# Top-64 attention on one core: the threshold is picked on another engine, the candidate runs interleave, and the order of each section changes

**Profile.** One profiled execution on the slowest core, in us unless ns is written; L12 is line 12 of the kernel. 1 busy time (PEld: TensorE's weight loads), 2 busy tenths in 40 slices (PEclk: granted clock), 3 DMA queues, 4 the chain that ended last, 5 costly groups with the idle time before them and its releaser, 6 DMA issues. The chain is left out here.

```text
span 1696.1 us, 32155 instructions
## 1 busy us (share of the span) xinstructions
PE 1463.6 (86%) x9017; PEld 838.3 (49%) x9056; DVE 1306.9 (77%) x4239; ACT 1137.6 (67%) x2357; POOL 546.3 (32%) x1220
## 2 busy tenths in 40 slices
PE   5699999989977897997489929999999999999976
PEld 2345455549843443443145515555555555555554
DVE  5688888852354565554899969999999999999961
ACT  3177777756513423333789929999999999999953
POOL 3056665523372540000222303323323322332320
PEclk8599999999957998998599959999999999999977
DMA  6601110013211220003312202122122212212000
GB/s 175 192 26 37 36 34 26 23 31 114 97 48 50 94 93 13 0 1 78 75 26 63 63 2 63 33 63 63 38 56 62 49 45 62 62 32 70 8 26 13
DMA packets 58130, 90.83 MB, mean 54 GB/s; under 512 B 12807, under 2 KB 29073, under 8 KB 57809
## 3 DMA queue, kind: packets, MB, share of 16 engines
q1 hardware_dynamic: 55954, 85.23, 18.8%
q0 software_dynamic: 2048, 4.20, 0.8%
HBM read 55.84 MB, written 25.03 MB: 48 GB/s over the span
## 5 line engine op out<-in xcount | busy, mean ns | idle before, releaser
L1649 PE MATMUL a_ps_o<-a_kT,a_v 128*65 128x512 f32 (+3 forms) x768 | 296.7, 496 | 11.6 <-DVE g_x L2067 10.2
L1603 PE MATMUL a_ps_s<-a_k,a_q 64*128 64x128 f32 (+6 forms) x960 | 206.6, 492 | 56.6 <-DVE a_sc L1936 47.7
L1631 PE MATMUL a_ps_t<-g_ident,a_sc 128*128 128x128 f32 x1152 | 230.0, 283 | 1.6 <-ACT a_short L1821 1.6
L1821 ACT ACTIVATE a_short<-a_sc,a_cutoff 128x128 bf16<-128x128 f32 (+7 forms) x256 | 182.7, 762 | 54.9 <-DVE a_cutoff L2046 54.9
L1936 DVE TENSOR_SCALAR_CACHE_REDUCE a_sc<-a_ps_s,g_search 128x1024 f32<-128x1024 f32 (+7 forms) x256 | 206.6, 808 | 12.3 <-PE a_ps_s L1605 12.0
L749 DVE TENSOR_REDUCE a_top<-a_ps_row 128x1 f32<-128x512 f32 (+3 forms) x384 | 196.3, 553 | 25.5 <-PE a_ps_row L587 20.5
L1946 DVE SCALAR_TENSOR_TENSOR a_below<-a_sc,a_centre,a_side 128x640 f32<-128x640 f32 (+7 forms) x256 | 208.1, 815 | 9.8 <-POOL a_centre L1750 8.7
L1633 PE MATMUL a_ps_t<-a_minus,a_short 128*128 128x128 bf16 x1152 | 215.5, 223 | 0.0
L1811 ACT ACTIVATE a_trash<-a_sc,a_search 128x1024 bf16<-128x1024 f32 (+7 forms) x256 | 195.7, 766 | 28.7 <-DVE a_sc L1936 27.7
L713 ACT ACTIVATE a_prob<-a_ps_col 128x1024 f32<-128x1024 f32 (+7 forms) x256 | 159.2, 650 | 72.7 <-PE a_ps_col L600 69.6
L1830 ACT ACTIVATE a_kT<-a_ps_t 128x512 f32<-128x512 f32 x288 | 169.8, 590 | 56.8 <-PE a_ps_t L1633 56.1
(11 more groups left out here) (275 smaller groups left out, 2770.6 us busy)
## 6 DMA issues: line engine op xcount, KB each, us to landing
a_q<-q1turned SPq DMA_DIRECT2D x64, 256.0 KB, 4.6
a_k<-k1turned SPq DMA_DIRECT2D x64, 256.0 KB, 5.0
a_v<-g_v SPq DMA_DIRECT2D x32, 260.0 KB, 5.1
q1turned<-p_full SPq DMA_DIRECT2D x32, 256.0 KB, 2.0
stack<-p_parts SPq DMA_DIRECT2D x12, 256.0 KB, 3.7
stack<-ls_parts SPq DMA_DIRECT2D x12, 256.0 KB, 4.0
le_q<-stack SPq DMA_DIRECT2D x32, 96.0 KB, 2.1
le_k<-stack SPq DMA_DIRECT2D x32, 96.0 KB, 2.1
```

The costliest lines, as they stand in the source:

```text
L1603: pe.matmul(ps_s[:, j % 2, b, 0:half], q[rows, a.p, i * P:width], k[rows, a.p, b * half:(b + 1) * half], start=True, stop=True)
L1631: pe.matmul(out, sc[:, a.slot, OFF[i] + c * P:OFF[i] + (c + 1) * P], g.ident[:, :], is_transpose=True, start=True, stop=False)
L1649: m = pe.matmul(ps_o[0:VW1, lo // HALF, (lo % HALF) * P:CH], v[:, a.p, c, :], kT[:, (a.p + x) % 2, at * P:to * P], start=(c == 0), stop=(c ...
L1821: act.activation(short[:, cols(i)], sc[:, a.slot, cols(i)], ACT.Relu, scale=-STEEP, bias=cutoff[:, a.p, i:i + 1]).then_inc(gated, 1)
```

**Starting point.**

| | us |
|---|---|
| time before, median of 3 runs | 1695.43 (1692.1 to 1697.37) |
| profiled execution, own time | 1697.85 |
| its span in the profile | 1696.1 |
| busy over the span: PE | 1463.6 (86%) |
| busy over the span: DVE | 1306.9 (77%) |
| busy over the span: ACT | 1137.6 (67%) |
| busy over the span: POOL | 546.3 (32%) |

**Reference program.**

```python
scores = jnp.einsum('bhqd,bhkd->bhqk', q, k) / np.sqrt(DHEAD)
causal_mask = jnp.triu(jnp.ones((S, S), bool), k=1)
scores = jnp.where(causal_mask[None, None], NEG_INF, scores)
topk_vals, _ = jax.lax.top_k(scores, TOP_K)
threshold = topk_vals[..., -1:]
scores = jnp.where(scores < threshold, NEG_INF, scores)
weights = jax.nn.softmax(scores, axis=-1)
out = jnp.einsum('bhqk,bhkd->bhqd', weights, v)
out = out.transpose(0, 2, 1, 3).reshape(B, S, Q_HEADS * DHEAD)
return out @ Wo.T
```

**Patch.** The five operations that pick the 64th value (the product of the hit mask and the sorted list, its sum, the verdict, and the two that make the threshold) leave DVE. GpSimd does them instead, with the sum as four halving additions and the verdict in two steps. Each of the three runs of a tile takes every third column in place of a contiguous third. The score tiles 1 and 2 are made by one matmul each and no longer by two of half the width on two groups of rows. The order of the sections is new on PE, ACT, DVE and GpSimd. A waiting step of DVE ahead of the reciprocals (`here`) is gone.

```diff
-        MARKS = [4, 1, 7, 2, 0, 5, 3, 6]
+        MARKS = [2, 4, 1, 7, 0, 6, 5, 3]
+        FINAL = 7
...
-            banks = 2 if i else 1
+            banks = 2 if i >= HALF - 1 else 1
...
+                def pick(a):
+
+                    if not a.there:
+                        return
+                    wait(pool, flag_back, a.m)
+                    pool.wait_ge(sorted_ready, a.m + 1)
+                    after(did(pool.tensor_tensor(picked[:, :, :], hit[:, a.p, :, :], sorted_[:, a.p, :, :], ALU.mult)))
+                    after(did(pool.tensor_tensor(picked[:, :, 0:8], picked[:, :, 0:8], picked[:, :, 8:16], ALU.add)))
+                    after(did(pool.tensor_tensor(picked[:, :, 0:4], picked[:, :, 0:4], picked[:, :, 4:8], ALU.add)))
+                    after(did(pool.tensor_tensor(picked[:, :, 0:2], picked[:, :, 0:2], picked[:, :, 2:4], ALU.add)))
+                    after(did(pool.tensor_tensor(key[:, :], picked[:, :, 0], picked[:, :, 1], ALU.add)))
+                    pool.wait_ge(weak_ready, a.m + 1)
+                    number = did(pool.tensor_tensor(lack[:, :], key[:, :], least[:, :], ALU.subtract))
+                    did(pool.tensor_tensor(turned_key[:, :], key[:, :], turn_of[:, a.p, :], ALU.mult))
+                    after(number)
+                    pool.tensor_scalar(verdict[:, :], lack[:, :], 0.0, None, ALU.is_lt).then_inc(verdict_ready, 1)
+                    after(number + 1)
+                    pool.tensor_tensor(thr[:, a.p, :], turned_key[:, :], centre[:, a.p, :], ALU.add).then_inc(keyed, 1)
...
+                    choose_side(late[1])
                     seed(late[-1])
+                    place(late[2])
                     move(late[0])
-                    choose_side(late[0])
-                    place(late[1])
+                    pick(late[2])
...
                             for run in range(RUNS):
                                 m = did(dve.max(best[:, a.p, i, run, :],
-                                                below[:, lo + w * run // RUNS:lo + w * (run + 1) // RUNS]))
+                                                below[:, lo + run:lo + w:RUNS]))
...
-                    weak[a.m] = did(dve.tensor_reduce(least[:, NARROWEST:TB], best[:, a.p, NARROWEST:TB, :, 7],
-                                                      AX.X, ALU.max))
-
-                def pick(a):
...
-                    pace[a.m] = did(dve.tensor_tensor(picked[:, :, :], hit[:, a.p, :, :], sorted_[:, a.p, :, :], ALU.mult))
...
-                    pace[a.m] = did(dve.tensor_reduce(key[:, :], picked[:, :, :], AX.X, ALU.add))
...
-                    dve.tensor_tensor(verdict[:, :], key[:, :], least[:, :], ALU.is_lt).then_inc(verdict_ready, 1)
...
-                    pace[a.m] = did(dve.tensor_tensor(turned_key[:, :], key[:, :], turn_of[:, a.p, :], ALU.mult))
...
-                    pace[a.m] = did(dve.tensor_tensor(thr[:, a.p, :], turned_key[:, :], centre[:, a.p, :], ALU.add))
+                    wait(dve, verdict_ready, a.m)
+                    dve.tensor_reduce(least[:, NARROWEST:TB], best[:, a.p, NARROWEST:TB, :, 7],
+                                      AX.X, ALU.max).then_inc(weak_ready, 1)
...
-                    after(pace.get(a.m, 0))
+                    dve.wait_ge(keyed, a.m + 1)
                     any_bad = dve.value_load(flag[0:1, TB:TB + 1], min_val=0, max_val=8 * TB * P)
...
                     dve.wait_ge(proj_ready, a.m * TB + hi)
-                    here()
```

More of the change, by code:

```diff
@@ L1488, in attend_layer1 @@
         picked = r.sb("picked", [P, TB, NB])
+        lack = r.sb("lack", [P, TB])
         hits = r.sb("hits", [P, TB])
@@ L1510, in attend_layer1 @@
         tallied = [r.sem("tallied0"), r.sem("tallied1")]
-        marked = r.sem("marked")
+        marked, sorted_ready, weak_ready, keyed = r.sem("marked"), r.sem("sorted_ready"), r.sem("weak_ready"), r.sem("keyed")
         verdict_ready, flag_back, redo = r.sem("verdict_ready"), r.sem("flag_back"), r.sem("redo")
@@ L1670, in section @@
                         pe.wait_ge(table_in, 16 * 6)
+                    weigh(late[4], 6)
+                    weigh(late[4], 7)
+                    weigh(late[4], 8)
+                    flag_rows(late[3])
+                    scores(late[0], 2)
+                    scores(late[0], 3)
+                    project(late[4], 0)
+                    project(late[4], 1)
+                    project(late[4], 2)
+                    project(late[4], 3)
+                    project(late[4], 4)
+                    project(late[4], 5)
@@ L1671, in section @@
+                    scores(late[0], 4)
+                    scores(late[0], 5)
+                    turn(late[3], 0)
+                    project(late[4], 6)
+                    scores(late[0], 6)
+                    project(late[4], 7)
+                    turn(late[3], 1)
+                    scores(late[0], 7)
+                    turn(late[3], 2)
                     turn(late[3], 3)
-                    scores(late[0], 7)
+                    weigh(late[3], 0)
+                    weigh(late[3], 1)
@@ L1673, in section @@
+                    scores(late[-1], 0)
                     turn(late[3], 4)
+                    weigh(late[3], 2)
                     weigh(late[3], 3)
                     turn(late[3], 5)
+                    turn(late[3], 6)
                     weigh(late[3], 4)
-                    turn(late[3], 6)
+                    turn(late[3], 7)
                     weigh(late[3], 5)
-                    turn(late[3], 7)
-                    weigh(late[3], 6)
                     turn(late[3], 8)
-                    weigh(late[3], 7)
@@ L1683, in section @@
[L1683 to L1691, removed]
-                    scores(late[-1], 1)
-                    scores(late[-1], 2)
-                    project(late[3], 6)
-                    turn(late[2], 0)
@@ L1696, in section @@
[L1696 to L1705, removed]
+                    scores(late[-1], 1)
                 pe.wait_ge(mask_in, 16)
@@ L1842, in section @@
                     late = heads(n, i4, h)
+                    count(late[1], 1, 1)
                     weights(late[4], 5)
-                    count(late[1], 1, 0)
+                    count(late[1], 1, 2)
                     weights(late[4], 6)
-                    count(late[1], 1, 1)
+                    count(late[1], 1, 3)
                     weights(late[4], 7)
-                    count(late[1], 1, 2)
+                    count(late[1], 1, 4)
+                    count(late[1], 1, 5)
+                    count(late[1], 1, 6)
                     weights(late[4], 8)
-                    count(late[1], 1, 3)
-                    count(late[1], 1, 4)
+                    count(late[0], 0, 0)
                     copy_out(late[4])
+                    count(late[1], 1, 7)
+                    count(late[0], 0, 1)
                     gate(late[3], 0)
@@ L1855, in section @@
                     gate(late[3], 2)
-                    count(late[1], 1, 5)
                     gate(late[3], 3)
-                    count(late[1], 1, 6)
-                    count(late[0], 0, 0)
                     gate(late[3], 5)
                     gate(late[3], 4)
+                    gate(late[3], 7)
                     weights(late[3], 0)
-                    count(late[0], 0, 1)
-                    count(late[1], 1, 7)
-                    gate(late[3], 7)
                     gate(late[3], 6)
@@ L1868, in section @@
                     count(late[0], 0, 2)
-                    weights(late[3], 2)
                     count(late[0], 0, 3)
@@ L1872, in section @@
                     count(late[0], 0, 5)
+                    weights(late[3], 2)
+                    count(late[0], 0, 6)
+                    count(late[0], 0, 7)
                     weights(late[3], 3)
-                    count(late[0], 0, 6)
+                    count(late[0], 1, 0)
                     weights(late[3], 4)
-                    count(late[0], 0, 7)
                 sections(act, section, True)
@@ L1883, in _ @@
                 made = [0]
-                lane, pace, weak = {}, {}, {}
+                lane = {}
                 def did(ins):
@@ L1894, in after @@
                         dve.wait_ge(step, number)
[L1896 to L1900, removed]
                 def do_again(p, b, i):
@@ L1958, in sort @@
                         after(lane.get((a.m, i), 0))
+                    if stage == 1 and i == FINAL:
+                        wait(dve, sorted_ready, a.m)
                     if i >= NARROWEST:
@@ L1969, in sort @@
                         else:
-                            m = did(dve.max(sorted_[:, a.p, i, 8:16], rest[:, i, :]))
+                            m = dve.max(sorted_[:, a.p, i, 8:16], rest[:, i, :])
+                            if i == FINAL:
+                                m.then_inc(sorted_ready, 1)
+                                return
+                            m = did(m)
```

(87 more changed lines are left out.)

**Estimate beforehand.** DVE set the old pace at 25 us per head; afterwards DVE, PE and ACT stand almost level, at 24.3 us. Saving 21 us over 30 heads plus 10 us for the repair, 31 us in all, gives 1664 us, range 1642 to 1690.

**Effect.** Run time went up by 4.3%.

The changed kernel takes 1767.6 us (median, 1767.48 to 1770.85) where the kernel before takes 1694.8 us: a ratio of 1.0434, 95% interval 1.0414 to 1.0455. It is 4.3% slower.

What follows compares the result with a forecast made beforehand.

Steps and rivals of the forecast that it cites:

- The step that failed: Max of the runs on DVE: every-third-column runs priced as contiguous ones, as the element count stays; no added time.
- way to the slower side: Three-column stride slows 18 maxima per head by 0.1 us each, 1.8 us in all; near 1720 us, slower at 0.07.
- The repair: One tile's repair in layer 1: interleaving removes it, a little over half likely; 10 us of 18 counted.
- a repair at 18 us: Price of repairing one flagged tile: eight rounds 2.32 us apart on DVE, everything else held, near 18 us.
- Taking the five operations off DVE: Layer 1 heads: five pick operations leave DVE, about 1.02 us less per head, leaving DVE at 23.74 us.
- The head: Steady part of layer 1: 24.3 us per head, 0.7 less, which over 30 heads is 21 us.
- The pick on GpSimd: Pick moved to GpSimd: about 4 us long, hidden if the order leaves room between last sort and cut-off.
- Level engines: Per head DVE at 23.7, PE 23.8 and ACT 23.4 us stand almost level; none can be kept full.
- The single matmuls: Score tiles 1 and 2 on PE by one matmul each: about 0.3 us more per head.

**Why the prediction was wrong.**

The forecast was 1664 us, 31 us faster, with 1642 to 1690 as range. The kernel takes 1767.6 us against 1694.8 us.

**The main cause.** The three runs of a tile take every third column. With that one slice put back to contiguous thirds the changed kernel takes 1679.2 us (ratio 0.989 to the kernel before), and with that one slice put into the kernel before, that kernel takes 1771.1 us (1.042). On one chip, the changed kernel took 1767.6 us and a version with a stride of two 1677.4 us: 90 us apart. The cost has three parts, read from the cut-offs (the cut-off is a DVE instruction that runs once per head as soon as the thresholds stand; a head's time is the distance between two of them):

1. The max itself. 18 maxima per head take 467 ns on average in place of 389: 1.4 us more per head on DVE, the engine that sets the pace (with overlaps taken out its busy time grows from 23.92 to 25.14 us). A head takes 25.45 us, and 24.23 us with contiguous runs: over 30 heads about 37 us.
2. A second repaired tile. Its head and the next are 31.3 us longer. It is there in both kernels with every third column, and in neither with contiguous runs nor in the one with a stride of two; with both repairs left out the changed kernel takes 1702.0 us, 66 us less (measured on another chip; by the distances in the changed kernel's own trace the two repairs are 69.6 us).
3. The clock of PE. Six heads outside the repairs are 28.3 to 29.7 us long as PE falls to 1.2 GHz for 10 to 14 us, 22 us together (five heads in a second trace of the same kernel); the kernel before has none of that length there, the one with contiguous runs two, the one with a stride of two none. The kernel before with every third column alone has shorter falls in 9 heads, where it had one. That the falls go with the interleaving is shown by these counts. That it works through PE's wait for DVE's score copies is not shown: the scores of tile 4 wait 1.1 to 1.3 us with every third column and not at all with contiguous runs or a stride of two (1050 to 1550 us), but only five of 13 such waits have a fall right behind them, and the kernel before waits 1.0 us elsewhere in every head and keeps its clock.

**The step that failed.** "The strided runs I price as the contiguous ones, since the element count stays." The element count didn't set the price alone: it is 1.02 ns per element contiguous and 1.42 with a stride of three. The prediction had this as its way to the slower side, at 0.1 us per max and 1720 us; 0.08 us was measured. So the mechanism was named and the size of the max was near, but it got a chance of 0.07. Even that branch ended 48 us short: it put DVE 0.8 us per head above its old pace, where heads at full clock took 0.5 us more, and it had neither the second repair nor the falls of the clock. It was a question which no row of the kernel before answered, since nothing there took a max with a stride, and such a gap deserves an even chance, not a default.

**The repair.** The prediction hoped that interleaving would remove the one repair, at a little over half, and counted 10 us for it. Wherever the repair was left in, one early tile was repaired (896 or 512 wide), and every third column brought a second one. It also put a repair at 18 us, the eight rounds on DVE. In the kernel before it lengthens three heads by 34.1 us together, nearly double: everything behind it drains and refills, and PE restarts at the lower clock. And it gave no chance at all to a second flag. The test compares the picked value with the eighth of each run, so any new division of the columns can crowd one run that wasn't crowded; there was one flagged tile among 256, so one repair to lose and many tiles that could gain one. The early 896 wide tile is flagged with contiguous thirds, with every third column and with a stride of two, which speaks against one crowded run as its reason; which test raised either flag stays open.

**What held.** Taking the five operations off DVE was put at 1.02 us per head, and DVE at 23.74 us: with contiguous runs it is busy 23.92 us. The head was expected at 24.3 us and takes 24.23 us. The pick on GpSimd was put at 4 us and hidden; its nine operations sum to about 3.2 us by their means, and no engine is seen waiting for it. Level engines (PE 23.7, DVE 23.9, ACT 23.3 us per head with contiguous runs) were named as what keeps them from being full; that it costs much is not borne out, as DVE is idle 0.31 us of a head there and 0.24 us in the kernel before. Without the hope for the repair the forecast would have been 1695 less 21, 1674 us, and 1679.2 us was measured with contiguous runs; that kernel repaired the narrower early tile, which is about 10 us cheaper, so part of the nearness is luck.

**The single matmuls.** The prediction charged PE 0.3 us per head for making score tiles 1 and 2 by one matmul each, which put it level with DVE. It is 0.5 us (PE busy 23.76 us in a head, 23.26 with the half-width matmuls put back). With them the kernel took 1747.9 us, but its heads between the repairs were as long (26.43 and 26.52 us). Of the 25 us between the traces 20 lie elsewhere, ahead of the first cut-off (10.2 us, of which 8.2 stand before the first instruction that the matmuls touch) and in a narrower first repaired tile (10.0 us).

**What to carry to other kernels.**

A slice with a stride is a different instruction for the engine that reads it, even when it has as many elements: look for a row with that stride, and where there is none, measure the one instruction before relying on it; here a stride of two float32 was free and a stride of three cost 20% of the max. Price a rare slow path by the distance between two repeated marks around it, not by its own instructions: here 31 to 38 us for 13 to 17 us of work. And where three engines are level, a microsecond on one of them can come back as a falling clock on another, so that the loss is larger than the busy time added: here 22 us of falls beside 37 us of slower heads.

**What the runs showed of the hardware.**

An addition on GpSimd of 128x64 takes 1380 ns in the kernel before (median) and 318 ns in the changed one, at the same shape. The timeline of the kernel before shows it beside DVE's 1024 wide product of two tiles, ending 0.2 us after it:

```profile
1299.08 1.27 DVE L1946 SCALAR_TENSOR_TENSOR a_below<-a_sc,a_centre,a_side 128x1024 f32<-128x1024 f32 x1
1299.15 1.38 POOL L1770 TENSOR_TENSOR a_some<-a_hit 128x64 f32<-128x64 f32 x1
```

In that trace 30 of the 32 additions lie beside this product (median 1380 ns); the two that don't take 317 and 319 ns. The group in the changed kernel, 1100 to 1500 us:

```profile
L1772 POOL TENSOR_TENSOR a_some<-a_hit 128x64 f32<-128x64 f32 x15 | 4.8, 318 | 0.0
```

So a short operation on GpSimd can last as long as the DVE operation beside it. The Trainium skill, page "GPSIMD Engine Reference", section "Specifications", states that GpSimd shares its SBUF interfaces with VectorE and contends with instructions that have two SBUF inputs; the product is such a one, and these traces agree with 1380 against 318 ns. It cost no time here, as GpSimd has slack in both orders.

The first flagged tile differs between the two sets of experiments, each on a chip of its own: 896 wide in the sixth head, or 512 wide in the fifth, and the second is about 10 us cheaper to repair (28.3 against 38.3 us). Whether that is the chip is not shown. Comparisons of less than that between the sets say nothing here; each ratio to the kernel before is taken on one chip.
